# Attention and Mamba layers on one core: width logits added by VectorE in half of the groups, row logits on ScalarE, values made once a batch

**Trace summary.** One profiled execution on the slowest core, in us unless ns is written; L12 is line 12 of the kernel. 1 busy time (PEld: TensorE's weight loads), 2 busy tenths in 40 slices (PEclk: granted clock), 3 DMA queues, 4 the chain that ended last, 5 costly groups with the idle time before them and its releaser, 6 DMA issues. The chain is left out here.

```text
span 6744.9 us, 70480 instructions
## 1 busy us (share of the span) xinstructions
PE 6156.4 (91%) x21072; PEld 3088.7 (46%) x21072; DVE 4167.6 (62%) x4745; ACT 2831.5 (42%) x3926; POOL 4052.7 (60%) x1865
## 2 busy tenths in 40 slices
PE   7999999999999799999999999978999999999997
PEld 3554555455555455545555555543333333333332
DVE  4553553554455455355455535526898898888889
ACT  2333333333333333333333333325555665665554
POOL 2664666466366366546736636644776677677666
PEclk8998999899899899899989989988999999999999
DMA  1000000000000000000000000021222222222222
GB/s 42 4 5 7 4 3 8 2 5 5 3 5 26 9 4 5 7 2 5 6 2 5 6 4 4 5 74 55 69 80 72 74 81 74 72 76 82 74 72 71
DMA packets 106476, 204.22 MB, mean 30 GB/s; under 512 B 19488, under 2 KB 20128, under 8 KB 104752
## 3 DMA queue, kind: packets, MB, share of 16 engines
q1 hardware_dynamic: 102784, 189.36, 9.1%
q0 software_dynamic: 3376, 11.01, 0.7%
HBM read 183.03 MB, written 17.30 MB: 30 GB/s over the span
## 5 line engine op out<-in xcount | busy, mean ns | idle before, releaser
L290 POOL TENSOR_TENSOR a_p_sum<-a_p_sum,a_probs 128x1024 f32<-128x1024 f32 x896 | 2156.6, 2407 | 905.7 <-ACT a_probs L369 882.3
L410 DVE TENSOR_REDUCE a_col_max<-a_mx 128x8 f32<-128x512 f32 x2048 | 1370.8, 689 | 1177.5 <-PE a_mx L556 1177.3
L369 ACT ACTIVATE a_probs<-a_scores 128x1024 f32<-128x1024 f32 x1024 | 1050.3, 1026 | 2118.4 <-PE a_scores L574 2116.9
L923 POOL TENSOR_TENSOR m_work<-m_du,m_work 128x1024 f32<-128x1024 f32 x512 | 1216.6, 2391 | 550.1 <-DVE m_work L1072 441.0
L1097 DVE TENSOR_TENSOR_SCAN m_work<-m_da,m_state,m_work 128x512 f32<-128x512 f32 x1024 | 1256.2, 1269 | 98.8 <-ACT m_da L1023 91.1
L585 PE MATMUL a_oa<-a_probs,a_v 128*64 128x512 f32 x4096 | 1111.1, 622 | 0.1
L1193 PE MATMUL m_yp<-m_work,m_ident 128*128 128x512 f32 x2048 | 1048.0, 635 | 0.0
L572 PE MATMUL a_scores<-a_m_hi,a_k_pos 128*128 128x512 f32 x2048 | 942.9, 460 | 11.2 <-DVE a_m_pos L433 11.2
L556 PE MATMUL a_mx<-a_k_pos,a_m_hi 128*128 128x512 f32 x2048 | 843.5, 441 | 4.2 <-DVE a_rh L404 4.2
L573 PE MATMUL a_scores<-a_m_lo,a_k_hl 128*128 128x512 f32 x2048 | 834.9, 408 | 0.0
L574 PE MATMUL a_scores<-a_m_pos,a_pos 128*128 128x512 f32 x2048 | 829.9, 405 | 0.0
(11 more groups left out here) (140 smaller groups left out, 5349.2 us busy)
## 6 DMA issues: line engine op xcount, KB each, us to landing
m_work<-b_rows SPq DMA_DIRECT2D x512, 256.0 KB, 3.2
a_xn<-x SPq DMA_DIRECT2D x2, 4096.0 KB, 16.2
a_x_res<-x SPq DMA_DIRECT2D x64, 128.0 KB, 2.7
x<-a_x_res POOLq DMA_DIRECT2D x64, 128.0 KB, 2.3
m_work<-x SPq DMA_DIRECT2D x2, 4096.0 KB, 14.8
m_x_in<-x SPq DMA_DIRECT2D x16, 512.0 KB, 3.7
m_x_res<-x SPq DMA_DIRECT2D x16, 512.0 KB, 4.7
out<-m_x_res SPq DMA_DIRECT2D x16, 512.0 KB, 4.2
```

The costliest lines, as they stand in the source:

```text
L290: nc.gpsimd.tensor_tensor(p_sum[:, sl, :, :], p_sum[:, sl, :, :], probs[:, g % RP, :, :], ALU.add).then_inc(sum_pool, 1)
L369: nc.scalar.activation(probs[:, g % RP, :, :], sc[:, g % 2, :, :], ACT.Exp).then_inc(exp_act, 1)
L410: nc.vector.tensor_reduce(col_max[:, qt, c * 8:(c + 1) * 8], mx[:, k % 2, :].rearrange("p (y x) -> p y x", x=WW), AX.X, ALU.max).then_inc( ...
L923: nc.gpsimd.tensor_tensor(h[:, st % HR, :, :], du[:, q, 2 * pair:2 * pair + 2, :], b_all[:, st % BR, :].unsqueeze(1).to_broadcast([P, 2, T ...
```

**Old kernel.**

| what | value |
|---|---|
| median of 3 runs | 6754.53 us (6735.71 to 6780.65) |
| the profiled execution's own time, its span | 6746.53 us, 6744.9 us |
| TensorE busy, share of the span | 6156.4 us, 91% |
| VectorE, ScalarE, GpSimd busy | 4167.6, 2831.5, 4052.7 us |
| 90 to 4780 us (attention): TensorE busy, granted clock | 4309.93 us of 4690, 0.92 |
| 90 to 4780 us: VectorE, ScalarE, GpSimd busy | 2397.17, 1655.02, 2676.80 us |
| 4780 to 6745 us (Mamba): TensorE busy, granted clock | 1800.05 us of 1965, 0.98 |

**Computes.**

```python
qkv = einsum('bchw,oc->bohw', group_norm(x), qkv_w)          # q, k, v: 8 (batch, head) pairs
attn = einsum('bnd,bdm->bnm', q, k) * 64 ** -0.5
attn = attn + height_logit[n, y of key m] + width_logit[n, x of key m]   # q . rel_k
attn = softmax(attn, axis=-1)
x = x + einsum('bnm,bmd->bnd', attn, v)
# layer 1: x = x + mamba(group_norm(x))                     (not touched)
```

**Modification.** Score products: the high part of the width logits no longer rides with the keys. Each 128 keys get two products (low parts with queries; keys with the row logits) and a third one for both parts of the width logits in 8 groups only. In the other 8 (2, 5, 8, 11 to 15) VectorE adds the width logits to the scores in PSUM, before the exponential.

The row logits less the maximum are made by ScalarE in eight activations instead of by VectorE in four subtractions; the 32 maxima are spread over groups 0 to 10 (before: 1 to 12), `turn` follows group 13 (before: 14). Height logits go to the spare PSUM bank a block ahead. The residual add moves from GpSimd to VectorE, the store to SyncE. GpSimd makes two low parts per block instead of one, and copies the keys by DMA.

The values of all heads are made once a batch and written to DRAM; each head reads its own back. The products with `w_val` and the turning of values leave the preparation of each head.

```diff
-        MAX_COUNT = (0, 2, 2, 3, 2, 3, 3, 3, 3, 3, 3, 3, 2, 0, 0, 0)
+        MAX_COUNT = (2, 3, 3, 3, 3, 3, 3, 3, 3, 3, 3, 0, 0, 0, 0, 0)
-        HEIGHT_AT, HEIGHT_COPY_AT, LESS_AT, TURN_AT, R_HI_AT, R_LO_AT, TAKE_AT = 0, 1, 13, 14, 14, 15, 2
+        HEIGHT_AT, HEIGHT_COPY_AT, LESS_AT, TURN_AT, R_HI_AT, R_LO_AT = 14, 0, 11, 13, 13, 15
+        TAKE_AT, TOTAL_AT, SPREAD_AT, INVERT_AT, NORM_AT, FIRST_AT = 2, 4, 5, 4, 6, 10
+        Q_LOW_AT, W_LOW_AT = 6, 9
+        ADD = (2, 5, 8, 11, 12, 13, 14, 15)
...
+                for u in range(V_UNITS):                     # SyncE, once a batch
+                    sp.wait_ge(v_act, b * V_UNITS + u + 1)
+                    for h in range(HEADS):
+                        sp.dma_start(v_rows[h, :, 2 * u:2 * u + 2, :],
+                                     v_tiles(u).rearrange("p (t h d) -> p h t d", t=2, h=HEADS)[:, h]).then_inc(v_out[u % RP], 16)
...
+                    sp.dma_start(v_all[:, :, :], v_rows[bass.ds(h, 1), :, :, :].rearrange("o p t d -> (o p) t d")).then_inc(v_in, 16)
...
+                    def less_max(B):                         # ScalarE
+                        act.wait_ge(max_dve, B + 1)
+                        for half in range(2):
+                            r = slice(half * D, half * D + D)
+                            for qt in range(QT):
+                                nc.scalar.activation(r_less[r, qt, D:3 * D].rearrange("p (h a y) -> p h a y", h=2, a=2),
+                                                     rh[r, qt, 1 - half:1 - half + HH].rearrange("p (h y) -> p h y", h=2)
+                                                     .unsqueeze(2).to_broadcast([D, 2, 2, 32]), ACT.Identity,
+                                                     bias=q_max[r, qt:qt + 1], scale=-1.0).then_inc(less_act, 1)
...
                         for g in range(NG):                  # ScalarE, body
-                            act.wait_ge(score_mm, B * NG + g + 1)
+                            if g in ADD:
+                                act.wait_ge(add_dve, added(B, g))
+                            else:
+                                act.wait_ge(score_mm, B * NG + g + 1)
...
+                            if after and g == LESS_AT:
+                                less_max(B + 1)
...
+                    def add_width(B, i, g):                  # VectorE
+                        dve.wait_ge(score_mm, B * NG + g + 1)
+                        stand_apart(dve, passed)
+                        nc.vector.tensor_tensor(sc[:, g % 2, :, :], sc[:, g % 2, :, :],
+                                                w_all[:, bass.ds(i * QB, QB)].unsqueeze(1).to_broadcast([P, GK, QB]), ALU.add).then_inc(add_dve, 1)
...
                             if after:                        # VectorE, body
-                                column_max(B + 1, MAX_AT[g])
+                                column_max(B + 1, MAX_AT[g][:1])
+                            if after and g == LESS_AT:
+                                query_max(B + 1)
                             if after and g == R_LO_AT:
                                 r_lo(B + 1, 1 - sl)
-                            if after and g == LESS_AT:
-                                less_max(B + 1)
+                            if g in ADD:
+                                add_width(B, i, g)
+                            if after:
+                                column_max(B + 1, MAX_AT[g][1:])
...
-                        nc.tensor.matmul(sc[:, g % 2, j, :], k_pos[:, keys], m_hi[:, sl, :], start=True, stop=False)
-                        nc.tensor.matmul(sc[:, g % 2, j, :], k_hl[:, keys], m_lo[:, sl, :], start=False, stop=False)
-                        mm = nc.tensor.matmul(sc[:, g % 2, j, :], pos[:, kp * P:(kp + 1) * P], m_pos[:, sl, half, :],
-                                              start=False, stop=True)
+                        nc.tensor.matmul(sc[:, g % 2, j, :], k_hl[:, keys], m_lo[:, sl, :], start=True, stop=False)
+                        mm = nc.tensor.matmul(sc[:, g % 2, j, :], k_row[:, keys], m_pos[:, sl, kt // (NKT // 2), :],
+                                              start=False, stop=(g in ADD))
+                        if g not in ADD:
+                            mm = nc.tensor.matmul(sc[:, g % 2, j, :], x_twice[:, :], m_w[:, sl, :], start=False, stop=True)
...
-                    for u in range(16, 24):                  # TensorE, preparation of a head
-                        bank_free(u)
-                        for half in range(2):
-                            for k in range(KT):
-                                max_scores(H * NB, 0, 4 * (u - 16) + 2 * half + k)
-                                value_product(u, half, k)
-                    turn_values(24)
-                    turn_values(25)
-                    turn(H * NB)
-                    turn_values(26)
-                    turn_values(27)
+                    for k in range(QT * NCH):
+                        if k == 0 or k == NCH // 2:
+                            pe.wait_ge(k_in[2 * k // NCH], H * 32 + 32)
+                        max_scores(H * NB, 0, k)
+                    turn(H * NB)
+                    pe.wait_ge(rh_dve, H * NB + 1)
+                    height_logits(H * NB + 1, 1, H * NB)
```

More of the change, by code:

```diff
@@ L34 @@
 YQ = QB // WW
-PREP_UNITS = 28
-PREP_ACT, PREP_DVE, BLK_ACT = 36, 16, 3
+PREP_UNITS = 16
+PREP_ACT, PREP_DVE, BLK_ACT = 24, 16, 4
+V_UNITS = NKT // 2
 RP = 4
@@ L159, in attention_layer @@
         t["gps"] = mi
-        rh_ps = mx[:, 0, 0:QT * 66].rearrange("p (t r) -> p t r", t=QT)
+        rh_ps = mi[:, 0:QT * 66].rearrange("p (t r) -> p t r", t=QT)
         s = {n: sem("a_" + n) for n in ("gn_dve", "gn_pe", "gn_act")}
-        const_in, x_in, wh_in = (sem("a_" + n) for n in ("const_in", "x_in", "wh_in"))
+        const_in, x_in, wh_in, v_in = (sem("a_" + n) for n in ("const_in", "x_in", "wh_in", "v_in"))
+        k_in = [sem(f"a_k_in{k}") for k in range(2)]
+        v_out = [sem(f"a_v_out{k}") for k in range(RP)]
+        v_mm, v_act, add_dve = (sem("a_" + n) for n in ("v_mm", "v_act", "add_dve"))
         res_in, x1_out = ([sem(f"a_{n}{k}") for k in range(2)] for n in ("res_in", "x1_out"))
@@ L219, in _, with head_weights @@
             for dst, src in ((hrel[:, 0:REL], height_rel), (wrel[:, 0:REL], width_rel),
-                             (ident[:, :], identity), (gavg[:, :], group_mean)):
+                             (ident[:, :], identity), (gavg[:, :], group_mean), (w_val[:, :, :], w_v)):
                 sp.dma_start(dst, src).then_inc(const_in, 16)
+            def head_weights(h):
+                for k in range(KT):
+                    for role in range(2):
+                        sp.dma_start(w_head[:, k, 1 - role, :], w_qk[k * P:(k + 1) * P, bass.ds(h, 1), role, :]
+                                     .rearrange("p o d -> p (o d)")).then_inc(wh_in, 16)
+            head_weights(0)
             with sp.Fori(0, BATCH) as b:
@@ L224, in _ @@
                 sp.dma_start(xn[:, :, :], x[bass.ds(b, 1), :, :].rearrange("o (k p) l -> (o p) k l", p=P)).then_inc(x_in, 16)
+                for u in range(V_UNITS):
[3 more added lines that the diff above has]
+                                     v_tiles(u).rearrange("p (t h d) -> p h t d", t=2, h=HEADS)[:, h]).then_inc(v_out[u % RP], 16)
+                for k in range(RP):
+                    sp.wait_ge(v_out[k], b * (16 * HEADS * V_UNITS // RP) + 16 * HEADS * V_UNITS // RP)
@@ L225, in _ @@
+                stand_apart(sp, passed)
                 with sp.Fori(0, HEADS) as h:
                     H = b * HEADS + h
-                    sp.wait_ge(proj_mm, H * PREP_UNITS)
-                    for k in range(KT):
[L229 to L232, removed]
@@ L233, in _, with residual_in @@
-                    for i in range(NB):
+                    sp.wait_ge(pv_mm, PV0 + H * NB * NG)
+                    stand_apart(sp, passed)
+                    sp.dma_start(v_all[:, :, :], v_rows[bass.ds(h, 1), :, :, :].rearrange("o p t d -> (o p) t d")).then_inc(v_in, 16)
+                    def residual_in(i):
                         sp.wait_ge(x1_out[i % 2], H * (8 * NB) + 16 * (i // 2))
+                        stand_apart(sp, passed)
                         sp.dma_start(x_res[:, i % 2, :], x[bass.ds(b, 1), bass.ds(h * D, D), i * QB:(i + 1) * QB]
@@ L236, in _, with store @@
                                      .rearrange("o c l -> (o c) l")).then_inc(res_in[i % 2], 16)
+                    def store(i):
+                        sp.wait_ge(out_dve, H * NB + i + 1)
+                        stand_apart(sp, passed)
+                        sp.dma_start(x1[bass.ds(b, 1), bass.ds(h * D, D), i * QB:(i + 1) * QB].rearrange("o c l -> (o c) l"),
+                                     x_res[:, i % 2, :]).then_inc(x1_out[i % 2], 16)
+                    for i in range(NB):
+                        residual_in(i)
+                        if i > 0:
+                            store(i - 1)
```

(76 more changed lines are left out.)

151 lines of the change are left out of this document (58 added, 93 removed).

**Estimate beforehand.** TensorE, 92% busy, was taken to set the attention stage's time. Blocks 293 us plus preparation 110 less values 70 gave 333 us, so about 6420 us; the prediction was 6410 us, range 6250 to 6610 us.

**After the run.** The edit saved 4.1% of the run time.

The changed kernel took 6483.92 us (median of 4 runs, 6472.15 to 6491.56), the kernel before 6767.59 us in the same comparison: ratio 0.959, 95% interval 0.9554 to 0.9627. The predicted time was 6410 us.

The account below looks back on a forecast made before the run.

Parts of the forecast that it names:

- the removed products: Attention stage, TensorE: one of three score products gone in 8 of 16 groups, 3.7 us a block, about 235 us.
- The middle blocks: Attention stage: a middle block of about 60 us falls by some 4 to 5 us, counted as 56 x 4.8.
- TensorE's wait of 3.48 us for the row logits: TensorE's only long idle stretch in a block; its gain was expected, but not in full.
- 2 us of new waiting at the block's end: Group 11's addition queues behind 3.4 us of sums and maximum, delaying an exponential group 13 needs: about 2 us waiting.
- 1.5 us at the column maxima: Groups 2 and 5: additions on VectorE delay the column maxima, 1.5 us more waiting.
- The eight activations: Row logits on ScalarE instead of VectorE's 5.37 us of subtractions: estimate 2.5 us for eight short operations.
- The queue at group 11: VectorE: the addition queues behind 3.4 us of sums and maximum, delaying an exponential; part of about 2 us waiting.
- The last block of a head: About 42 us long, without maxima; falls by 3 us, counted as 8 x 3.
- The preparation: Between heads: 32 maxima take about 27 us alone instead of 40; with transposes gone, 14 us a head, 110 us.
- Making the values once: Once a batch, outside the heads' preparation: costs about 35 us a batch, 70 us.
- The strongest way to the other side: Additions contend with GpSimd, VectorE passes TensorE in groups 11 to 15, blocks grow 4 us, about 6900 us; slower 0.05.

**Why the prediction was right or wrong.**

**The outcome and its main cause.** The kernel became 4.1% faster (6767.59 to 6483.92 us), chiefly because the four subtractions that make the row logits left VectorE. They contended there with GpSimd's adds, and TensorE waited 3.48 us for them in each middle block. Done alone in the kernel before, this move saved 217 us; undone in the changed kernel without additions, it cost 234 us. The 1,024 removed products gave nothing net: with the width product back on TensorE in all groups and no additions, the kernel took 6490.26 us (ratio 0.9571 to the kernel before, against 0.959). That holds with the row logits on ScalarE. With the subtractions left on VectorE the removed products were worth 107 us (6724.19 against 6616.9 us, the latter a single run), and the row logits' move 133 us on top of them. So the two parts overlap, and the larger share is the row logits' in either order.

**Direction and range: right.** Faster was forecast at 0.90, with 6410 us in a range of 6250 to 6610 us; 6484 us lies in it. The forecast gain was 344 us (its terms add up to 333), the measured one 284 us, and the kernel before was 13 us slower in this comparison. The middle blocks came out 281 us shorter where 269 us were forecast (56 x 4.8). All the rest was forecast 64 us shorter (last blocks 24, preparation 110, less 70 for the values) and came out 6 us longer. So what fell short lies outside the middle blocks.

**The middle blocks: the total right, its make-up in part luck.** The prediction took 3.7 us a block off for the removed products, named TensorE's wait of 3.48 us for the row logits, set 2 us of new waiting at the block's end and 1.5 us at the column maxima against them, and wrote 4.8 us. These four terms come to 3.7 us, even with the whole wait gained; with 3.7 the forecast would have been about 6480 us. By the same terms the additions gain 3.7 - 2 - 1.5 = 0.2 us a block, and the gain is the row logits' move; that is what the experiments showed, though the prediction put the removed products first. Measured over seven blocks, the distance fell from 416.6 to 381.5 us, 5.0 us a block: TensorE's idle time from 3.5 to 3.0 us, its busy time from 56.0 to 51.5 us. The new waits are 2.01 + 0.41 us at the block's end (2 forecast), but only about 0.4 us at the maxima (50.0 us of such waits in the stage against 28.3 us without additions, over 56 blocks; 1.5 us forecast). The eight activations, put at 2.5 us with no measured row behind it, took 2.58 us.

The sum left out the clock. It was granted at 0.96 over two blocks before and at 1.00 after. In the kernel before TensorE stood 3.48 us and its products then started 0.43 us apart; waits of 2.01 us in the kernel after were not followed by that in the blocks shown. The Trainium skill, "TensorE: Matmul & The Clock Gate", section "What's actually happening", says that the array runs at half clock after it has been idle; the trace agrees. In two of the seven blocks of the head looked at, products were also slow behind the totals, sixteen products of one column. With the row logits' move alone, TensorE's busy time for the same products fell by 2.0 us a block. This and the 3.7 us of removed products would be 5.7 us, and 4.5 us came; where the rest went was not traced.

**The queue at group 11: the mechanism right, its weight not seen.** The prediction had the addition of group 11 wait behind the row sums and the maximum and delay an exponential. It was booked as a deduction of about 2 us a block, and the wait is that long (109.7 us over 56 blocks), yet it cancels the gain of all eight additions. Without that single addition the kernel took 6354.86 us, 129 us less than the changed kernel and 135 us less than with no additions at all. TensorE's 109.7 us of waits for an exponential vanished.

**The last block of a head: wrong.** The prediction took 3 us off for it, 24 us in all. That block has no maxima, and its groups would need 2.13 us of TensorE where an addition replaces the product. GpSimd's add takes 2.4 us, and there are 15; in the third head its last eight follow one another without a pause in both kernels (19.6 and 19.5 us). From GpSimd's first add to the reciprocal of the totals it took 45.2 us before and 45.1 us after, means of the eight heads. TensorE's wait for GpSimd's sum, over the stage, is 17.4 us before, 7.2 us in the changed kernel without additions and 21.9 us with them. TensorE was no longer the limit there.

**The preparation: saved half of what was forecast.** The forecast was 14 us a head: 32 column maxima in 27 us alone, where they had taken 40 us while value products stood between them (VectorE waited for each). But 40 us was the longest of the eight heads; they took 33.8 us (granted clock 0.93) to 40.0 us (0.77), 36.7 in the mean. In the kernel after they run from

```profile
1135.72 1.29 DVE L446 TENSOR_REDUCE a_col_max<-a_mx 128x8 f32<-128x512 f32 x2 [0.29 <-PE a_mx L591]
...
1160.81 0.87 DVE L454 TENSOR_TENSOR a_row_sum<-a_rh,a_col_max 64x256 f32<-64x256 f32 x2
```

in 25.1 us (timeline of VectorE, first maxima and the row sums behind the last), in every head, so 11.6 us are saved. The stretch behind them got longer, and the prediction left that out. TensorE there, the same head of the kernel before and of the kernel after:

```profile
1230.55 1.09 PE L538 MATMUL a_scores<-a_ident,a_probs 128*128 128x128 f32 x8
1233.84 1.97 PE L563 MATMUL a_mx<-a_ident,a_r_less 128*128 128x128 f32 x8 [2.19 <-DVE a_r_less L426]
```

```profile
1164.80 1.97 PE L598 MATMUL a_mx<-a_ident,a_r_less 128*128 128x128 f32 x8 [4.82 <-ACT a_r_less L380]
...
1170.18 0.63 PE L607 MATMUL a_scores<-a_m_pos,a_k_row 128*128 128x512 f32 x1
1170.61 0.63 PE L610 MATMUL a_scores<-a_m_w,a_x_twice 128*128 128x512 f32 x1
```

Before, TensorE turned values (L538, 1.1 us) while the row logits were made, and waited 2.19 us; after, it has nothing else to do there and waits 4.82 us. From the row sums to the first score product it took 6.6 to 7.5 us, 6.8 in the mean, and now 8.7 us: 1.0 us more since ScalarE's eight activations (2.57 us) are slower than VectorE's subtractions when GpSimd rests (1.54 us), and 0.9 us since the turn takes 1.97 us in every head, where it took 1.09 us in most. TensorE's clock is at its lower level there, and it is already before the wait, while the maxima are taken. Busy times and granted clock of these two stretches, kernel before and kernel after:

```profile
1190.00:1230.00 40.00, 39.94 (x95) 14.13 (x95) 21.43 (x32) 4.66 (x9) 0.00 (x0) 0.75 0.00 1
```

```profile
1135.00:1160.00 25.00, 22.09 (x32) 9.03 (x32) 20.43 (x32) 3.12 (x6) 1.27 (x1) 0.50 0.00 1
```

Without the value products TensorE makes 32 products in 25 us, paced by VectorE, at 0.50. The first score products behind the wait are still 0.43 us apart, and from the first of them to GpSimd's first add it takes 7.0 us instead of 5.7. So 11.6 us less 1.9 and 1.3 us are left, and the stretch between two heads fell by 8.5 us where 17 us were forecast (14 and the 3 of the last block).

**Making the values once: its size right, a side effect missed.** It was priced at 35 us a batch. In the second batch it runs from TensorE's first product at 2146.4 us to the end of ScalarE's last copy at 2178.4 us, 32 us. Missed was that SyncE now issues the stores of a head before the load of the next batch's `x`. SyncE (L262 the store, L239 the load) and VectorE, kernel after, at the start of the second batch:

```profile
2114.15 0.53 SPq L262 DMA_DIRECT2D x<-a_x_res  x1
2115.51 0.40 SPq L239 DMA_DIRECT2D a_xn<-x  x1
...
2128.54 9.59 DVE L59 BATCH_NORM_STATS2 a_gn_stats<-a_xn 128x6 f32<-128x512 f32 x16 [14.54 <-DMA a_xn<-x]
```

and kernel before:

```profile
2261.22 9.59 DVE L58 BATCH_NORM_STATS2 a_gn_stats<-a_xn 128x6 f32<-128x512 f32 x16 [2.55 <-issue]
```

It waits 14.54 us for the load where it waited 2.55 us, 12 us lost once. Moving the load back was not tried. The stretch between the batches was forecast to grow by 18 us (35 less 14 and 3) and grew by 36 us; these 12 us are the larger part of the difference.

**The strongest way to the other side did not happen.** It was that the additions contend with GpSimd as the row sums do. They take 1.21 to 1.23 us each in all 512 cases, with GpSimd busy for 59% of the stage (2575 of 4380 us). The 6900 us set against it did not follow from 4 us in each of 64 blocks either, which with the terms for the preparation gives some 6970 us. The Trainium skill, "SBUF — State Buffer", section "Who interferes with whom", says that a VectorE instruction with two inputs in SBUF contends with a GpSimd instruction that reads SBUF, and one with at most one such input does not, outside the 2-port perf modes. The trace agrees: the additions have one operand in PSUM; row sums and subtractions have both in SBUF, and were 3.8 and 4.9 times as long beside GpSimd (3.30 against 0.87 us, 7.58 against 1.54 us).

**What to carry to other kernels.**

Before taking products off a busy TensorE, look for the engine that TensorE waits for, and for why that one is slow. Here an operation that contends with GpSimd, moved to an idle engine, was worth 217 us alone, and 1,024 products less added nothing to it. When work moves to an engine with an ordered queue, look at what stands ahead of it in that queue at that place: one addition behind 3.7 us of other work cancelled the gain of eight. Don't price an operation by its duration in another stage, unless the engine that it contends with does the same there. Don't price a stretch by one head when there are eight: the one that was read was the longest. And look at what else the removed work did: in the preparation the value products and the turning of values had kept TensorE busy. Without them its wait grew from 2.19 to 4.82 us, and it made the maxima at the lower clock and entered the first block with it.

**What the runs showed of the hardware.**

- The same four subtractions of 64x256 on VectorE, both operands in SBUF, took 1.54 us while GpSimd stood, 5.37 us beside two of its adds, and 7.58 us beside three; in the two slow cases they ended 0.6 and 0.3 us after GpSimd's adds did. Started one group earlier they only met one add more.
- GpSimd pays as well: its add of 128x1024 takes 2.38 us, but 2.59 us for the last one beside the subtractions, and 5.12 us for two in a row.
- An addition of 128x1024 float32 in place in PSUM, with the other operand broadcast from SBUF, takes 1.23 us on VectorE, with GpSimd busy as well.
- A wait of 3.06 us of TensorE was followed by products 0.43 us apart, one of 2.01 us was not.
- TensorE's clock was also lower where it hardly waited. In the run without additions one of the seven blocks of a head was granted 0.97 and took 56.7 us instead of 55.2, with TensorE idle for 0.2 us. The products 0.42 to 0.43 us apart stand there behind the sixteen one-column products that make the totals, 1.95 us of them:

```profile
1402.60 1.95 PE L631 MATMUL a_mi<-a_ones,a_p_sum 128*128 128x1 f32 x16
...
1405.01 0.63 PE L610 MATMUL a_scores<-a_m_w,a_x_twice 128*128 128x512 f32 x1
1405.43 0.63 PE L591 MATMUL a_mx<-a_k_pos,a_m_hi 128*128 128x512 f32 x1
```
